# First layer of a two-layer recurrent block: one store and three transfers for the keys' rows, and one wait for all rows ahead of the first attention

**Profile.** The page is one execution under the profiler, slowest core; times in us unless marked ns, Lnnn a source line. Parts: engine busy times, 40 slices in busy tenths (PEclk is TensorE's granted clock), DMA queues, the critical chain, the costliest instruction groups (busy, mean ns, idle before and its releaser), DMA issues. The chain is left out here.

```text
span 2862.7 us, 55058 instructions
## 1 busy us (share of the span) xinstructions
PE 2122.9 (74%) x15932; PEld 1160.4 (41%) x15932; DVE 1972.3 (69%) x7867; ACT 1715.2 (60%) x3745; POOL 892.5 (31%) x3437
## 2 busy tenths in 40 slices
PE   1899968567777776776578998685677777777766
PEld 1333333234444444444443333423443544444455
DVE  4457722397988897879425774245988898888783
ACT  2257744236777787777332776262477787777761
POOL 1100000016766554535120000000466665544440
PEclk9879977656788998888786999595578888898878
DMA  2400011322333433442133000212223343334303
GB/s 75 99 1 0 1 32 30 102 65 74 102 102 106 117 111 107 115 112 53 50 107 80 1 0 3 58 69 63 70 84 101 105 115 114 111 111 116 101 5 108
DMA packets 182463, 212.89 MB, mean 74 GB/s; under 512 B 73568, under 2 KB 157680, under 8 KB 181232
## 3 DMA queue, kind: packets, MB, share of 16 engines
q1 hardware_dynamic: 182176, 209.55, 25.8%
HBM read 112.39 MB, written 96.99 MB: 73 GB/s over the span
## 5 line engine op out<-in xcount | busy, mean ns | idle before, releaser
L1538 PE MATMUL pc<-mix,ex 128*128 128x128 f32 (+2 forms) x2560 | 519.5, 342 | 419.7 <-ACT aT L1650 262.6
L1538 PEld LDWEIGHTS pc<-mix,ex 128*128 128x128 f32 (+2 forms) x2560 | 375.0, 216 | 674.3 <-ACT aT L1650 265.1
L1518 PE MATMUL pb<-dots,kron_pre 128*128 128x116 f32 (+40 forms) x784 | 380.2, 607 | 60.6 <-DMA dots<-dots_dram 53.2
L641 ACT ACTIVATE pt<-st 128x512 f32<-128x512 f32 x512 | 296.7, 601 | 194.3 <-PE st L566 188.2
L663 DVE TENSOR_REDUCE mx<-sm 128x1 f32<-128x1024 f32 x256 | 307.1, 1219 | 107.8 <-PE sm L551 97.8
L1613 ACT ACTIVATE junk<-xs,bound 128x212 bf16<-128x212 f32 (+44 forms) x416 | 336.5, 809 | 26.8 <-POOL bound L1413 26.0
L1650 ACT COPY aT<-pc 68x128 f32<-68x128 f32 (+4 forms) x704 | 233.1, 337 | 176.1 <-PE pc L1538 173.8
L1738 DVE TENSOR_SCALAR_CACHE_REDUCE wk<-xs,bound 128x212 f32<-128x212 f32 (+25 forms) x208 | 170.2, 856 | 138.8 <-POOL bound L1413 138.8
L1625 ACT ACTIVATE below<-xs,bound 128x212 bf16<-128x212 f32 (+25 forms) x208 | 168.3, 809 | 153.3 <-POOL bound L1413 145.4
L1775 DVE MAX8 seg<-wk 128x8 f32<-128x26 f32 (+61 forms) x1664 | 243.2, 222 | 0.0
L1518 PEld LDWEIGHTS pb<-dots,kron_pre 128*128 128x128 f32 x784 | 157.5, 244 | 165.2 <-DMA dots<-dots_dram 84.4
(11 more groups left out here) (283 smaller groups left out, 3639.2 us busy)
## 6 DMA issues: line engine op xcount, KB each, us to landing
qT_dram<-qT SPq DMA_DIRECT2D x2, 4096.0 KB
qg<-qT_dram SPq DMA_DIRECT2D x64, 128.0 KB, 5.4
at_dram<-ostage SPq DMA_DIRECT2D x32, 256.0 KB, 6.1
mixed_out<-at_dram SPq DMA_DIRECT2D x16, 512.0 KB, 7.2
qsp<-qk_parts SPq DMA_DIRECT2D x6, 768.0 KB
dots_dram<-dstage SPq DMA_DIRECT2D x16, 249.0 KB
dots_dram<-dstage SPq DMA_DIRECT2D x16, 241.0 KB
dots_dram<-dstage SPq DMA_DIRECT2D x16, 233.0 KB
```

Source lines behind the costliest of these rows:

```text
L641: nc.scalar.activation(pt[:, kt, :], st[:, kt % 2, :], ACT.Exp).then_inc(st_free, 1)
L1518: mm = nc.tensor.matmul(pb[:, n % 2, 0:c1 - c0], kron_pre[:].rearrange("p h i -> p (h i)"), dots[:, t % 3, c0:c1], start=True, stop=not end)
L1538: mm = nc.tensor.matmul(pc[0:rows, b, m * P:(m + 1) * P], ex[:, p % 2, j, first_of[kb]:first_of[kb] + rows], mix[:, j, :], start=True, sto ...
```

**Starting point.**

| | before |
|---|---|
| median of 3 runs | 2845.92 us (2843.32 to 2859.07) |
| the profiled execution's own time | 2864.53 us |
| its span | 2862.7 us |
| TensorE busy in matmuls | 2122.9 us (74%) |
| VectorE busy | 1972.3 us (69%) |
| ScalarE busy | 1715.2 us (60%) |
| GpSimd busy | 892.5 us (31%) |
| DMA queue of the kernel's transfers | 209.55 MB, 25.8% of 16 engines' span |
| mean granted TensorE clock | 0.816 |

**Task.**

```python
def _mlp(x, w1, b1, w2, b2):
    h = jax.nn.gelu(x @ w1 + b1, approximate=False)
    return h @ w2 + b2
q = split_heads(_mlp(x, q_w1, q_b1, q_w2, q_b2))
k = split_heads(_mlp(x, k_w1, k_b1, k_w2, k_b2))
v = split_heads(_mlp(x, v_w1, v_b1, v_w2, v_b2))
attn = jnp.einsum('bhqd,bhkd->bhqk', q, k) * scale
attn = jax.nn.softmax(attn, axis=-1)
out = jnp.einsum('bhqk,bhkd->bhqd', attn, v)
...
x = x + s * g          # s: this attention projected, g: the gate
# second layer: attention with memory keys, top-64, mixed heads; gated the same way
```

**Modification.** Queries and keys are each stored when both chunks are there, in one transfer (the keys' parts that are needed twice in a second one). Keys of all heads are laid out by three transfers instead of six. SyncE waits for all six transfers of queries and keys inside the first stage's block; the waits of TensorE in the attention stage are gone, and so are the three semaphores that outlived the first stage.

```diff
-            def store(m, c, there):
-
-                cols = slice(c * 512, (c + 1) * 512)
-                sp.wait_ge(out_read, 2 * m + c + 1)
-                sp.dma_start(qk_parts[m, 0:SPLITS, :, cols].rearrange("j p n -> p j n"),
-                             parts[:, m, :, cols]).then_inc(there, 16)
+            for m, dst in enumerate((qsp, ksp)):
+                sp.wait_ge(out_read, 2 * (m + 1))
+                sp.dma_start(qk_parts[m, 0:SPLITS].rearrange("j p n -> p j n"), parts[:, m]
+                             ).then_inc(parts_stored, 16)
                 if m == 1:
-                    sp.dma_start(qk_parts[m, SPLITS:2 * SPLITS - 1, :, cols].rearrange("j p n -> p j n"),
-                                 parts[:, m, 0:SPLITS - 1, cols]).then_inc(there, 16)
-
-            def lay(m, dst, heads, there):
-
-                rows = qk_parts[m].rearrange("j (d h) n -> (j d) h n", h=H)
+                    sp.dma_start(qk_parts[m, SPLITS:2 * SPLITS - 1].rearrange("j p n -> p j n"),
+                                 parts[:, m, 0:SPLITS - 1]).then_inc(parts_stored, 16)
+                sp.wait_ge(parts_stored, 16 * (2 * m + 1))
+                rows = qk_parts[m].rearrange("j (d h) n -> (j d) (h n)", h=H)
                 for i in range(SPLITS):
                     r, at = SPLITS * i * DH0, i * DH0 * m
-                    sp.dma_start(dst[r:r + SPLITS * DH0, heads], rows[at:at + SPLITS * DH0, heads]
-                                 ).then_inc(there, 16)
-
-            for c in range(2):
-                store(0, c, q_stored)
-            sp.wait_ge(q_stored, 32)
-            lay(0, qsp, slice(0, H), spread_q)
-            for c in range(2):
-                store(1, c, k_stored)
-            sp.wait_ge(k_stored, 64)
-            lay(1, ksp, slice(0, FIRST), spread_k0)
-            lay(1, ksp, slice(FIRST, H), spread_k1)
+                    sp.dma_start(dst[r:r + SPLITS * DH0].rearrange("p h n -> p (h n)"),
+                                 rows[at:at + SPLITS * DH0]).then_inc(spread_in, 16)
+            sp.wait_ge(spread_in, 16 * 2 * SPLITS)
...
-                            pe.wait_ge(spread_q, 16 * SPLITS)
-                            pe.wait_ge(spread_k0, 16 * SPLITS)
                             for qt in range(NT):
                                 score_max(0, qt)
...
                             head(1, 1, False, 1, 1)
-                            pe.wait_ge(spread_k1, 16 * SPLITS)
```

More of the change, by code:

```diff
@@ L323, in at_least, with fresh @@
                 eng.wait_ge(s, value)
-        def fresh(ctx, *names, also=()):
+        def fresh(ctx, *names):
             sems = [sem(n, ctx) for n in names]
@@ L330, in _ @@
                 def _(pool):
-                    for s in list(also) + sems:
+                    for s in sems:
                         pool.sem_clear(s)
@@ L341, in program @@
             with ExitStack() as layer0:
-                spread_q, spread_k0, spread_k1 = [sem(n, layer0) for n in ("spread_q", "spread_k0", "spread_k1")]
                 va = sb("va", [P, NT, H, DH0 + 1], ctx=layer0)
@@ L360, in program @@
                     ps_o = ps("ps_o", [P, 2, 512], ctx)
-                    (q_in, k_in, v_in, ones_set, hid_ready, gelu_done, out_ready, out_read, q_stored, k_stored,
+                    (q_in, k_in, v_in, ones_set, hid_ready, gelu_done, out_ready, out_read, parts_stored, spread_in,
                      step, turned_over) = fresh(ctx, "q_in", "k_in", "v_in", "ones_set", "hid_ready", "gelu_done", "out_ready", "out_read",
-                                   "q_stored", "k_stored", "mlp_step", "w2_by_channel",
-                                   also=(spread_q, spread_k0, spread_k1))
+                                   "parts_stored", "spread_in", "mlp_step", "w2_by_channel")
                     there = (q_in, k_in, v_in)
                     LOADS = (5, 4, 4)
-                    FIRST = 4
                     STEPS = [(m, c) for m in range(3) for c in range(N // 512)]
```

**After the run.** The kernel now needs 0.56% more time.

The changed kernel takes 2866.65 us (median of 20 runs, 2854.18 to 2875.96) against 2851.66 us for the kernel before (20 runs, 2830.18 to 2867.81): ratio 1.0056, 95% interval 1.0036 to 1.0077. That is 16 us more (10 to 22), about half of the 29 us that were forecast.

What follows compares the result with a forecast made beforehand. The prediction took the keys' way through device memory as the bound between first stage and attention. Later loads, full wait and handover make 15 us a batch, 2 x 15 = 30 us, giving 2875 us, range 2860 to 2888.

Steps and rivals of the forecast that it cites:

- Where the kernel is bound: Between first stage and attention: keys' way through device memory binds; TensorE's first score matmul idles 7.41 us for heads 0 to 3.
- The keys' loads begin 3 us later: Before the keys' loads: query parts leave later and key parts no longer share the queue, 2 to 4 us, say 3.
- The load, 15.3 us, all waited for: Ahead of the attention: the whole key load, 15.3 us from first issue, is waited for; two thirds was hidden before.
- The handover of 2.3 us: From first stage to attention: SyncE's last load issue to the attention's first instruction, 2.3 us, now follows the keys' landing.
- Together 15 us a batch: At the first score matmul: start at about 135.3 instead of 120.4 us, 15 us later in each of two batches.
- Nothing gives this back: In the attention behind the wait: row maxima and scores form the same chain, only later, at an already granted clock of 0.50.

**Why the prediction was right about the standing and wrong that nothing gives it back.**

The change makes TensorE stand some 31 us longer per launch (two batches), because the attention now starts only when the keys of all 16 heads have come back from device memory. Part of that returns in the attention, which then runs, most of the time, for a shorter while at the half clock (granted 0.50, 1.2 GHz). What is left was measured as 16 us (10 to 22) in the first comparison and 23 us (14 to 32) in a second one on one chip, so that half of it returned or a quarter. That the time, 2866.65 us, still lies in the forecast's range of 2860 to 2888 is in part luck: the forecast added 29 us to a median of three runs, 2845.92 us, and 20 runs of the same kernel gave 2851.66.

- **Where the kernel is bound: right.** The forecast put the cost on the keys' way through device memory, ahead of the first score matmul. With only TensorE's wait moved to all rows, and stores and loads left alone, the kernel took 17 us more (8 to 27) and the first stage with its pause took 63 us in place of 51.2 to 52.0. The wait, not the merged store or the fewer transfers, is the main cause.
- **The keys' loads begin 3 us later: too much.** From the last value matmul's end to their first issue it took 1.8 us before and 3.1 after (in the second batch 2.2 and 3.3): 1.2 us. Halves stored early save little: behind the issue of the last key store SyncE still waited 7.8 us before, and 9.1 after. That the queries' loads, under way at the same time, hold these stores up is likely, but was not tested.
- **The load, 15.3 us, all waited for: slightly short.** From first issue to the end of SyncE's wait passed 17.1 us; the forecast took the end of the traffic, 130 us, for the end of the wait. **The handover of 2.3 us:** measured 2.1.
- **Together 15 us a batch: right.** Over two profiles of each kernel the first stage with its pause took 51.6 us on average before and 67.0 after: 15.3 a batch, 30.7 a launch. The sum hits so closely because two errors cancel: the later start was put 1.8 us too high and the load 1.8 us too low.
- **"Nothing gives this back", as the same chain runs later at a clock of 0.50 already granted there: this step failed.** The chain is the same, but how long the clock stays at 0.50 is not fixed. In two profiles each, the attentions took 266.6, 259.0, 259.3 and 255.8 us before and 247.8, 247.8, 248.0 and 264.4 after, on average 260.2 and 252.0: 8.2 us a batch, 16.4 a launch. 30.7 less 16.4 is 14, which fits the measured 16 within its interval; but four attentions of either kernel, up to 17 us apart, fix the size of the return only roughly. Each microsecond at half clock costs the attention about 0.4 us: 266.6 us at a mean clock of 0.87 hold 69 us at 0.50, 247.8 at 0.95 hold 25, and the 44 us between them made 18.8. The row that the forecast rested on (0.50 from 120 to 140 us) showed that the clock was low there and not until when; in that execution it rose only at 186 us.
- **What speaks for the clock.** The shorter attentions hold the same work on VectorE and ScalarE and more time at full clock. With the pauses of both kernels filled by matmuls that nothing reads, so that TensorE paused for 3 to 5 us in either, the two attentions of a launch together took 505.8 and 508.3 us in one profile each: with pauses alike nothing returned. The medians lay 26 us apart, with four runs of the one kernel too few to tell 31 us from 16. That the loads no longer run beside the first matmuls is not the reason in itself: from the first score matmul to the first exponential 15.8 us pass with them or without. By the granted clocks of whole runs, 15 to 30 us at half clock are missing outside the pauses (standard errors 13 and 8); at 0.4 us each that is, as an estimate, 6 to 12 us, against the 8 to 15 that returned.

The Trainium skill, page "TensorE: Matmul & The Clock Gate", part "Part 1: The HAM clock gate (the "warmup" mystery)", says that the number of matmuls that run cold (at half clock) behind a start varies from run to run for the same kernel. The traces agree: in the kernel before, the clock rose 65, 48, 28 and 29 us after the first score matmul, in the changed one 23, 23, 23 and 40.

What stays open: whether and why a longer pause makes an early rise likelier. Five of six attentions behind a pause of 19 us or more, among them both of the kernel with only the wait moved, took 248 us, and none of the six behind 7 to 8 us, two of them without loads beside them, was below 251; but twelve attentions are few, and the changed kernel's one of 264.4 us shows that it is no rule.

**What to carry to other kernels.**

Splitting a load so that the first consumer gets its part early was worth 11 us of standing a batch here (63 against 51.6 us of first stage and pause), and the second part cost the matmuls beside it nothing that the traces show; a wait for everything at a stage's end undoes this, puts the handover behind it, and brought the loss to 15 us. When an added pause lies where TensorE's clock is at half anyway, price the pause in full, and then look how long the clock stays low behind it in more than one execution: it can return a good part, and a single pair of profiles can show no loss at all where twenty runs show one.

**What the runs showed of the hardware.**

- In the first profile of the kernel before, TensorE's clock stayed at 0.50 for 65 and 48 us behind pauses of 7.4 and 7.7 us; in the first of the two, TensorE was busy for 10.00 of 10 us by the records in each stretch from 140 to 180 us.
- It can drop again near the attention's end: in the second profile of the kernel before 30 and 19 us ahead of it, and those attentions took 259.3 and 255.8 us although the clock had risen after 28 and 29. With the second group of key loads left out it rose after 28 us in both batches and dropped 9 and 30 us ahead of the end, in attentions of 251.6 and 258.8 us.
- Matmuls that fill a pause don't keep the clock up behind it: in the four filled attentions, with two more matmuls behind each of the first score matmul pairs, it fell within some 1 us of the first matmul three times and 16 us behind it once.
- 1.7 MB of loads beside the attention's first 10 us did not slow its matmuls: from the first score matmul to the first exponential passed 15.77 us with them and 15.76 to 15.79 without.
